# Second attention of a fused audio tower: one pipeline over its four chunks, with roots, row scalings and sums of squares on ScalarE

**Profiler page.** How to read it: one execution, slowest core, us unless ns; L and a number is a source line. 1 busy time by engine, 2 the same in 40 slices (tenths; PEclk the granted TensorE clock), 3 DMA queues, 4 the chain that set the end, 5 groups by cost and what they waited for, 6 DMA issues and landing times.

```text
span 1487.6 us, 22404 instructions
## 1 busy us (share of the span) xinstructions
PE 1206.5 (81%) x9446; PEld 948.5 (64%) x9446; DVE 745.6 (50%) x1461; ACT 365.7 (25%) x569; POOL 231.8 (16%) x186
## 2 busy tenths in 40 slices
PE   7788887958668988999999993799888986099990
PEld 2677764646545655878787872777566665088880
DVE  4565655757466546332636365688666554111112
ACT  2343333222121112322222220211134441011110
POOL 1000001331340000000000001244300001500005
PEclk9999998969579999999999997899979886599995
DMA  7000004000000000000000000000000000498843
GB/s 268 1 2 2 1 2 175 0 1 1 0 1 1 0 1 0 1 2 1 2 0 2 1 2 35 0 1 1 1 1 1 2 1 0 138 361 294 304 149 85
DMA packets 19390, 68.48 MB, mean 46 GB/s; under 512 B 5161, under 2 KB 11910, under 8 KB 13666
## 3 DMA queue, kind: packets, MB, share of 16 engines
q1 hardware_dynamic: 14802, 61.60, 11.2%
q0 software_dynamic: 4496, 5.54, 1.2%
HBM read 59.10 MB, written 8.00 MB: 45 GB/s over the span
## 4 chain that ended last, share of the span: by engine, by line
PE 64%; DVE 22%; issue 5%; POOL 5%; ACT 2%; DMA 1%; DVEq 0%; SPq 0%; POOLq 0%; ACTq 0%
PE ps L812 10%; PE ps L802 6%; PE ps L1198 5%; PE ps L1308 5%; PE ps L1094 4%; PE ps L1301 4%; PE ps L1183 3%; DVE work L1712 3%; DVE work L1711 3%; PE ps L1060 2%; PE ps L1148 2%; DVE stats L1622 2%; PE ps L826 2%; PE ps L1160 2%; PE ps L1249 2%
## 5 line engine op out<-in xcount | busy, mean ns | idle before, releaser
L678 POOL TENSOR_TENSOR var_eps<-moments,c_eps 92x4 f32<-92x4 f32 x32 | 10.5, 327 | 917.6 <-DVE mean L1629 917.5
L1374 ACT ACTIVATE work<-work 92x736 f32<-92x736 f32 x64 | 52.4, 819 | 168.5 <-DVE work L1712 168.5
L1198 PE MATMUL ps<-work,w2a 128*128 128x368 f32 x256 | 80.1, 473 | 3.6 <-issue 3.6
L1638 DVE TENSOR_TENSOR h<-h,ps 92x1024 f32<-92x1024 f32 x20 | 24.3, 1217 | 105.3 <-PE ps L1097 44.8
L1711 DVE TENSOR_REDUCE work<-ps 92x8 f32<-92x736 f32 x64 | 58.5, 914 | 30.9 <-PE ps L882 30.7
L1094 PE MATMUL ps<-wf,work 128*92 128x256 f32 x256 | 65.8, 415 | 6.0 <-DVE work L1964 6.0
L1198 PEld LDWEIGHTS ps<-work,w2a 128*128 128x128 f32 x256 | 48.3, 190 | 33.8 <-issue 4.2
L1570 ACT ACTIVATE work<-ps 128x512 f32<-128x512 f32 x38 | 22.7, 597 | 162.4 <-PE ps L1301 162.4
L1094 PEld LDWEIGHTS ps<-wf,work 128*92 128x92 f32 x256 | 43.3, 174 | 27.2 <-DVE work L1964 7.2
L1712 DVE TENSOR_TENSOR work<-ps,work 92x736 f32<-92x736 f32 x64 | 58.9, 920 | 2.2
L1060 PE MATMUL ps<-xT,wf 128*128 128x368 f32 x144 | 57.6, 554 | 0.0
(11 more groups left out here) (310 smaller groups left out, 2743.1 us busy)
## 6 DMA issues: line engine op xcount, KB each, us to landing
w2a<-in_W SPq DMA_DIRECT2D x20, 1024.0 KB, 7.0
w<-in_W SPq DMA_DIRECT2D x10, 1024.0 KB, 7.3
wf<-in_W SPq DMA_DIRECT2D x8, 1024.0 KB, 7.3
w2a<-in_w2a SPq DMA_DIRECT2D x1, 4096.0 KB, 12.1
w2a<-in_w SPq DMA_DIRECT2D x2, 1280.0 KB, 5.0
sorted_x<-zrow SPq DMA_DIRECT2D x19, 128.0 KB, 2.8
work<-sorted_x SPq DMA_DIRECT2D x19, 128.0 KB, 7.2
sorted_y<-work POOLq DMA_DIRECT2D x19, 128.0 KB, 5.2
```

Of the source, the lines that this page charges most:

```text
L1198: last = pe.matmul(pb[:, m, 0:CH], wt[:, j, m * P:(m + 1) * P], a2_uv[:, b, j, :], start=(b == 0 and j == 0), stop=(b == 1 and j == 7))
```

**Timings so far.**

| | us |
|---|---|
| median of 3 runs | 1489.58 (1483.22 to 1492.26) |
| profiled execution | 1489.27 |
| its span in the trace | 1487.6 |
| PE busy | 1206.5 (81%) |
| DVE busy | 745.6 (50%) |
| ACT busy | 365.7 (25%) |
| POOL busy | 231.8 (16%) |

**Computes.**

```python
qkv = x @ Wqkv + bqkv                                  # x = layernorm(h)
q, k, v = jnp.split(qkv, 3, axis=2)
q = q - q.mean(axis=2, keepdims=True)
k = k - k.mean(axis=2, keepdims=True)
q2 = q * q;  q2 = q2 / (q2.sum(axis=2, keepdims=True) + 1e-7)
q2 = q2 / max(sqrt(sum(q2 * q2, axis=-1)), 1e-12)      # over the features
k2 = k * k;  k2 = k2 / (k2.sum(axis=2, keepdims=True) + 1e-7)
k2 = k2 / max(sqrt(sum(k2 * k2, axis=-2)), 1e-12)      # over the tokens
kv = jnp.einsum('bnc,bnd->bcd', k2, v)
t2 = jnp.einsum('bnc,bcd->bnd', q2, kv) / math.sqrt(N)
h = h + (v + t2) @ Wln + bln
```

**Modification.** Instead of pairs, all four engines walk through the chunks in one order, in which the statistics of chunk u + 2 stand between the steps of chunk u. Five things move or change with it:

- both roots (q sums 92x4, k column sums 128x32) go from a POOL power to an ACT Sqrt;
- the scaling of the rows of k and of q goes from DVE to ACT (Copy with a scale per row);
- the sums of squares of q go from DVE to ACT (Square with an accumulated output);
- POOL does the four bias additions first and then the four roots of the layer norm;
- the order of PE's units in PSUM follows the new order.

```diff
-        "attn1": [(n, p + u) for p in PAIRS for n, u in
-                  [("k", 0), ("q", 0), ("v", 0), ("xT", 0), ("k", 1), ("q", 1), ("v", 1), ("kT", 0), ("kT", 1),
-                   ("qT", 0), ("qT", 1), ("xT", 1), ("A", 0), ("yT", 0), ("A", 1), ("y", 0), ("yT", 1), ("y", 1)]],
+        "attn1": [("k", 0), ("q", 0), ("v", 0), ("xT", 0), ("k", 1), ("q", 1), ("v", 1), ("xT", 1),
+                  ("kT", 0), ("qT", 0), ("k", 2), ("q", 2), ("A", 0), ("yT", 0), ("v", 2), ("xT", 2),
+                  ("kT", 1), ("qT", 1), ("y", 0), ("k", 3), ("q", 3), ("A", 1), ("yT", 1), ("v", 3),
+                  ("kT", 2), ("qT", 2), ("y", 1), ("kT", 3), ("qT", 3), ("A", 2), ("yT", 2),
+                  ("y", 2), ("A", 3), ("xT", 3), ("yT", 3), ("y", 3)],
...
# POOL
-                                pool.tensor_tensor(linear[u].root, linear[u].sum, c_half[0:T, 0:G], ALU.pow)\
-                                pool.tensor_tensor(linear[u].croot, linear[u].csum, c_half[:, 0:2 * 16], ALU.pow)\
...
+                        for u in range(UNROLL):
+                            bias_h(u, b_ln)
+                        for u in range(UNROLL):
+                            root(u)
...
# PE
+                for u in range(2):
+                    for n in "kqv":
+                        projection(n, u)
+                    next_xT(u)
+                for u in range(2):
+                    keys_T(u)
+                    queries_T(u)
+                    if u == 1:
+                        output(0)
+                    projection("k", u + 2)
+                    projection("q", u + 2)
+                    scores(u)
+                    mixture(u)
+                    projection("v", u + 2)
+                    if u == 0:
+                        next_xT(2)
+                keys_T(2)
+                queries_T(2)
+                output(1)
+                keys_T(3)
+                queries_T(3)
+                scores(2)
+                mixture(2)
+                output(2)
+                scores(3)
+                next_xT(3)
+                mixture(3)
+                output(3)
...
# ACT
+                def keys(u):
+                    l = linear[u]
+                    squared(0, u)
+                    for g in range(G):
+                        last = sc.activation(l.k[:, g, :], l.k[:, g, :], ACT.Copy, scale=l.r[:, 0, g:g + 1])
+                    last.then_inc(k_rows.up(), 1)
+
+                def query_sums(u):
+                    l = linear[u]
+                    squared(1, u)
+                    for g in range(G):
+                        last = sc.activation(l.scr, l.q[:, g, :], ACT.Square, accum_out=l.sum[:, g:g + 1])
+                        chain(last)
+                    sc.activation(l.root, l.sum, ACT.Sqrt).then_inc(s1_root.up(), 1)
+
+                def queries(u):
+                    l = linear[u]
+                    sc.wait_ge(q_scale.sem, q_scale.at(u + 1))
+                    for g in range(G):
+                        last = sc.activation(l.q[:, g, :], l.q[:, g, :], ACT.Copy, scale=l.f[:, 3, g:g + 1])
+                    last.then_inc(q_rows.up(), 1)
+
+                def columns(u):
...
+                    sc.wait_ge(col_sum.sem, col_sum.at(u + 1))
+                    sc.activation(l.croot, l.csum, ACT.Sqrt).then_inc(col_root.up(), 1)
...
+                for u in range(2):
+                    keys(u)
+                    query_sums(u)
+                    next_xT(u)
+                    queries(u)
+                for u in range(2):
+                    columns(u)
+                    keys(u + 2)
+                    query_sums(u + 2)
+                    mixed_T(u)
+                    if u == 0:
+                        next_xT(2)
+                    queries(u + 2)
+                columns(2)
+                columns(3)
+                mixed_T(2)
+                next_xT(3)
+                mixed_T(3)
...
# DVE
+                next_norm(0)
+                for u in range(2):
+                    statistics_of(0, u)
+                    statistics_of(1, u)
+                    values(u)
+                    if u == 0:
+                        next_norm(1)
+                    scale_q(u)
+                for u in range(2):
+                    sums_k(u)
+                    if u == 1:
+                        add_to_h(0, ("y", 0), True)
+                    statistics_of(0, u + 2)
+                    scale_kT(u)
+                    statistics_of(1, u + 2)
+                    mixing(u)
+                    values(u + 2)
+                    scale_q(u + 2)
+                    if u == 0:
+                        next_norm(2)
+                sums_k(2)
+                scale_kT(2)
+                add_to_h(1, ("y", 1), True)
+                next_norm(3)
+                sums_k(3)
+                mixing(2)
+                scale_kT(3)
+                add_to_h(2, ("y", 2), True)
+                mixing(3)
+                add_to_h(3, ("y", 3), True)
```

More of the change, by code:

```diff
@@ L192 @@
 CHAINS = {
-    "vector_step": {"tok": 8, "attn0": 56, "ffn0": 12, "attn1": 76, "ffn1": 120, "attn2": 38, "xquant": 10,
+    "vector_step": {"tok": 8, "attn0": 56, "ffn0": 12, "attn1": 52, "ffn1": 120, "attn2": 38, "xquant": 10,
                     "ffn2": 120, "attn3": 56, "place": 25},
-    "scalar_step": {},
+    "scalar_step": {"attn1": 24},
     "gpsimd_step": {"tok": 4, "attn0": 4, "ffn0": 4, "attn1": 4, "ffn1": 4, "attn2": 4, "ffn2": 20,
@@ L441, in tower @@
         means = signal("means", attn1=8)
-        squares = signal("squares", attn1=8)
-        s1_ready = signal("s1_ready", attn1=4)
+        q_scale = signal("q_scale", attn1=4)
         s1_root = signal("s1_root", attn1=4)
@@ L710, in _ @@
                     if stage == "attn1":
[L711 to L717, removed]
-                                pool.tensor_tensor(linear[u].root, linear[u].sum, c_half[0:T, 0:G], ALU.pow)\
-                                    .then_inc(s1_root.up(), 1)
-                            for u in pair:
-                                pool.wait_ge(col_sum.sem, col_sum.at(u + 1))
-                                pool.tensor_tensor(linear[u].croot, linear[u].csum, c_half[:, 0:2 * 16], ALU.pow)\
-                                    .then_inc(col_root.up(), 1)
-                            for u in pair:
-                                root(u)
+                        for u in range(UNROLL):
+                            bias_h(u, b_ln)
+                        for u in range(UNROLL):
+                            root(u)
                         continue
@@ L986, in _, with projection @@
             for _ in loop(pe, "attn1"):
[L987 to L990, removed]
+                def projection(n, u):
+                    part = "qkv".index(n)
+                    if n == "k" and u > 0:
+                        slots.emptied(pe, ("xT", u - 1))
+                    pb = slots.take(pe, (n, u))
+                    done(rows_by_w(pb, xT[:, u % 2], w_qkv[:, :, part * D:(part + 1) * D]), (n, u))
                 def transposes(n, u, ready, src):
@@ L1024, in output, with keys_T, queries_T @@
                     done(rows_by_w(pb, linear[u].yT, w_ln), ("y", u))
[L1026 to L1043, removed]
+                def keys_T(u):
+                    transposes("kT", u, k_rows, linear[u].k)
+                def queries_T(u):
+                    transposes("qT", u, q_rows, linear[u].q)
+                for u in range(2):
[26 more added lines that the diff above has]
+                output(3)
+                slots.emptied(pe, ("xT", 3))
             weights(pe, "ffn1")
@@ L1439, in _ @@
             for _ in loop(sc, "attn1"):
[L1440 to L1460, removed]
@@ new lines, in chain, with squared @@
+                def chain(ins):
+                    ins.then_inc(astep.up(), 1)
+                    sc.wait_ge(astep.sem, astep.now())
+                def squared(n, u):
+                    l = linear[u]
+                    dst = (l.k, l.q)[n]
+                    sc.wait_ge(means.sem, means.at(2 * u + n + 1))
+                    for g in range(G):
+                        last = sc.activation(dst[:, g, :], dst[:, g, :], ACT.Square, bias=l.nm[:, n, g:g + 1])
+                    chain(last)
@@ new lines, in queries @@
+                def queries(u):
+                    l = linear[u]
+                    sc.wait_ge(q_scale.sem, q_scale.at(u + 1))
+                    for g in range(G):
+                        last = sc.activation(l.q[:, g, :], l.q[:, g, :], ACT.Copy, scale=l.f[:, 3, g:g + 1])
+                    last.then_inc(q_rows.up(), 1)
+                def columns(u):
+                    l = linear[u]
+                    pb = slots.filled(sc, ("kT", u))
+                    sc.copy(l.kT, pb[:, :, 0:CH])
+                    free(sc.activation(l.sq, pb[:, :, 0:CH], ACT.Square), ("kT", u))
+                    pb = slots.filled(sc, ("qT", u))
+                    free(sc.copy(l.qT, pb[:, :, 0:CH]), ("qT", u))
```

(28 more changed lines are left out.)

**Effect.** Change in run time: +0.47%.

| | us |
|---|---|
| before, median of 17 runs | 1491.11 (1483.22 to 1495.53) |
| after, median of 17 runs | 1497.23 (1493.63 to 1500.55) |
| ratio | 1.0047, 95% interval 1.0033 to 1.0061 |
| span of the profiled execution after | 1495.7 (before 1487.6) |

The kernel became 0.47% slower, which is 7 us by the ratio (the two medians are 6.1 us apart). The stage of the second attention, from the mean of the layer norm of the last chunk in the stage before to the first instruction of DVE's next stage, took 135.9 us (284.4 to 420.3) instead of 130.8 (284.1 to 414.9). So of the 8.1 us between the two profiled executions 5.1 lie in the stage, 0.3 ahead of it and 2.7 behind it, where they cannot be pinned to a place.

A forecast was written before the change was run, and what follows sets the result against it. No engine fills the 131 us stage; a chain of waits led by DVE bounds it. DVE's work of 84 - 16 = 68 us plus 47 us of waits gives 115, 16 us less: predicted 1474 us, range 1460 to 1486.

The forecast's parts named there:

- What leaves the chain: Second attention stage: both roots leave POOL, 21.7 us of the chain; row work leaves DVE, 16 us, leaving 68 busy.
- The sum of VectorE's waits: Second attention stage, new order walked: DVE waits some 47 us in all, added to 68 us of work.
- the fill: Start of the second attention stage: DVE waits some 10 us for ACT.
- v of the next chunk: Second attention stage: DVE waits 5 to 6 us twice, as PE must first do the mixture, 1.9 to 3.7 us.
- around the transposes: Second attention stage: DVE waits 8 us around the transposes.
- the outputs in the drain: End of the stage: DVE waits 17 to 20 us, where chunk 3's scores stand behind chunk 2's output.
- The rival: ACT's eight roots: 16 function reloads at 2 us cost 32 us, time 1505 us; slower by over 1% given 0.07.
- Nothing behind the stage should change: After the second attention stage: no change expected from moving and reordering the work.
- ScalarE as a serial worker: Second attention stage: ACT's work rises from 28.5 to about 55 us, no limit by its sum.

**Why the prediction was wrong.**

The forecast was 1474 us, a gain of 16; the kernel took 1497.2, a loss of about 7 (ratio 1.0047, 1.0033 to 1.0061). The main cause: the new order of the chunks on the engines, not the new division of work. With the same work on the same engines in the old order of pairs the kernel took 1466.7 us (ratio to before 0.9838), and the stage of the second attention 106.9 us instead of 135.9 (130.8 before the change).

- **What leaves the chain: right in kind.** The roots were to leave GpSimd, and 16 us of row work were to leave VectorE, which would be 68 us busy in the stage; it was 66.3. With the roots moved alone the kernel took 1477.0 us and the stage shrank by 13.9 us, not by the 21.7 us that the two root pairs held on the chain of waits, mostly because scores of 2.8 us a pair, which had run on TensorE beneath the second root, came to the surface.
- **The sum of VectorE's waits: the step that failed.** VectorE was to be idle for some 47 us in the stage and was idle for 69.6; the difference of 22.6 is nearly the whole error of 23. Measured against the terms of the sum: the fill 13.7 us (forecast 10), of which 7.6 are waits for the k projections, put at nothing; v of the next chunk 8.8 and 9.6 us (5 to 6 each); around the transposes 11.2 (8); the outputs in the drain 8.8 and 11.2 (17 to 20 together, about right). Put at nothing were also 1.8 us for the output of chunk 0 and 4.3 us in gaps of under 0.2 us each.
- **First thing missed: ScalarE's queue.** The sum has no wait of VectorE for the projections of chunk 1. In fact they need the transposed x of that chunk, whose copy out of PSUM stood behind the squares, scaling, sums and root of chunk 0: TensorE stood still for 10.1 us, and VectorE then for 5.0. With this copy and the next one moved ahead the stage fell from 135.9 to 125.9 us and the kernel to 1486.9 us.
- **Second thing missed: TensorE's clock.** The waits for v, put at 5 to 6 us, hold a mixture and a projection of 16 matmuls; that fits only the shorter time of a mixture, 1.9 us, and the rate of long rows, 10.6 us for 48 matmuls. Between waits of 1 to 10 us the granted clock of the stage was 0.77, a mean of the two levels 2.4 and 1.2 GHz, and the projections on the chain took 5.0 to 6.7 us, the mixtures 3.5 to 3.7. With idle matmuls in the waits the clock was 1.00, the pieces took 3.7 and 1.9 us, and the stage fell by 13.4 us (kernel 1481.2 us). The Trainium skill, "TensorE: Matmul & The Clock Gate", section "HAM oscillation — how this bites in real kernels", tells of pieces of work shorter than the waits for DMA between them, each of which starts at the low clock. The trace agrees, here with waits for other engines: 5.5 against 3.7 us for the same 16 matmuls. The clock accounts for a part of the missed forecast, but not by itself for the distance to the kernel before, which had the same mean clock of 0.77 in the stage and whose first mixture of each pair also took 3.7 us. Idle matmuls in the kernel before were not tried.
- **Third: the drain was priced, but not held against the old one.** From the scores of chunk 2 to the end the stage took 36.1 us, before 26.2, with the same work in pairs 22.1. A pair overlaps the scores of one chunk with the mixing and the output of the other; the pipeline finishes chunk 2's output first. With both cures, copies first and waits filled, this part still took 29.1 us, and the part ahead of it 84.2, as long as the 84.8 of the pairs. So of the 29.0 us between pipeline and pairs, 22.6 come from the ScalarE queue and the clock together, and the 6.4 that remain lie in the drain. Against the pairs with filled waits, at a granted clock of 1.00 in both, the drain is 29.1 against 19.7 us, and only half of that is the output ahead of the scores (4.8 us). The other half (4.6 us) lies between the scores and the mixture of chunk 2, where VectorE's queue has the addition of chunk 1, a norm and the k sums of chunk 3 ahead of the mixing; some 1 us of it are idle matmuls that outlast this. That these two orders are the cause is read from the traces; no run changed them in the pipeline.
- **The rival, a table load of 2 us at each change between Sqrt and Square or Copy, did not happen.** A load took 1.28 us, as the loads of other stages in the trace before had, and the stage has one, not 16. The Trainium skill, "ScalarE: Activation LUTs", section "Table sets: the hidden batching unit", says that cheap functions, copy among them, are part of every set. The trace agrees, with one load for eight roots and the copies between them; the squares between them needed none either. The load is on the chain, but the fast kernel in pairs has it too. "Nothing behind the stage should change" was not quite so: ScalarE loads a table once more right behind it (at 423.4 and 424.9, before only at 418.1). No cost of that shows there: the first matmul that reads the next stage's tile `picks` began 27.0 us after the end of the stage, before 27.4.
- **ScalarE as a serial worker: rightly no limit.** Its 52 us (forecast 55) are in the fast kernel in pairs too, 51.4.

**What to carry to other kernels.**

A change that moves work and reorders it should be priced as two: here the move was worth 24 us and the order cost 31. In a chain that passes from engine to engine, a copy out of PSUM that feeds the next projections belongs at the head of its engine's queue, and a pipeline that takes one chunk at a time wants something independent for TensorE between scores and output, at the end too, and nothing ahead of the mixing in VectorE's queue that can wait (both read from the drains, not tried). Price TensorE's short pieces between waits at what such pieces took in the trace (3.7 us for a mixture), not at what long rows took.

**What the runs showed of the hardware.**

Idle matmuls can pay: with 204 of them TensorE was busy 117.3 us instead of 94.9, the granted clock was 1.00 instead of 0.77, and the stage was 13.4 us shorter. In the kernel in pairs, idle matmuls that outlasted their wait by some 4 us in each pair brought the clock from 0.87 to 1.00, but the stage took 108.2 us instead of 106.9. A power of 128x32 elements on GpSimd took 5.4 us, the Sqrt on ScalarE 0.23 us. A table load of ScalarE took 1.28 us, and the root behind it began 10 ns later.
